# Ranks within the routing parts: a running sum on VectorE and two counting products, in place of one product for each batch and choice

**Profile.** How to read it: one execution, slowest core, us unless ns; L and a number is a source line. 1 busy time by engine, 2 the same in 40 slices (tenths; PEclk the granted TensorE clock), 3 DMA queues, 4 the chain that set the end, 5 groups by cost and what they waited for, 6 DMA issues and landing times.

```text
span 1890.3 us, 36630 instructions
## 1 busy us (share of the span) xinstructions
PE 1837.5 (97%) x10612; PEld 1359.5 (72%) x10613; DVE 1282.1 (68%) x3173; ACT 947.9 (50%) x3625; POOL 541.5 (29%) x721
## 2 busy tenths in 40 slices
PE   6999999999999999999999999999999999999995
PEld 5887888766668888766667888765667888865663
DVE  3777778754467878764567878764466888865456
ACT  4646777622226776732235776642224777652221
POOL 3662212440032332540032232531032332530014
PEclk9999999999999999999999999999999999999998
DMA  6423320256662430246663340236663431136666
GB/s 165 118 84 107 101 101 2 88 133 147 147 159 86 134 116 6 85 121 145 146 161 85 120 142 11 85 87 150 147 166 83 138 116 44 43 96 146 148 167 167
DMA packets 255292, 212.37 MB, mean 112 GB/s; under 512 B 145826, under 2 KB 226420, under 8 KB 255028
## 3 DMA queue, kind: packets, MB, share of 16 engines
q1 hardware_dynamic: 240808, 174.74, 34.1%
q0 software_dynamic: 13952, 35.33, 6.4%
q10 hardware_dynamic: 380, 0.38, 0.1%
HBM read 137.32 MB, written 73.05 MB: 111 GB/s over the span
## 4 chain that ended last, share of the span: by engine, by line
PE 84%; DVE 5%; ACT 4%; issue 2%; DMA 2%; POOL 2%; SPq 0%; POOLq 0%; DVEq 0%; ACTq 0%
PE ps L937 24%; PE ps L963 13%; PE ps L816 11%; PE ps L903 9%; PE ps L879 5%; PE ps L848 4%; PE ps L868 4%; ACT parena L1288 3%; PE ps L824 3%; PE ps L798 2%; PE ps L931 2%; PE ps L836 1%; PE ps L780 1%; PE ps L742 1%; PE ps L895 1%
## 5 line engine op out<-in xcount | busy, mean ns | idle before, releaser
L937 PE MATMUL ps<-arena,xeT 128*128 x1120 | 509.5, 594 | 0.0
L1288 ACT ACTIVATE parena<-ps,nmax 112x112 f32<-112x112 f32 x1024 | 344.7, 385 | 98.9 <-DVE nmax L1637 98.9
L937 PEld LDWEIGHTS ps<-arena,xeT 128*128 128x128 f32 x1120 | 210.7, 191 | 192.8 <-issue 186.8
L591 POOL TENSOR_TENSOR qk<-qk,rope 128x448 f32<-128x448 f32 x128 | 146.4, 1144 | 546.1 <-DVE rope L1620 546.0
L1337 ACT ACTIVATE parena<-ps,er 128x512 f32<-128x512 f32 x140 | 96.2, 687 | 374.9 <-PE ps L937 374.9
L816 PE MATMUL ps<-xnT,wqk_s 128*128 128x224 f32 x1280 | 273.5, 357 | 0.0
L570 POOL DMA_INDIRECT y_in<-sorted_y,pos x114 | 111.1, 975 | 498.5 <-DMA sorted_y<-tarena 396.4
L1288 ACT ACTIVATION_READ_ACCUMULATOR parena<-ps,nmax 112x1 f32 x1024 | 244.7, 239 | 0.0
L903 PE MATMUL ps<-wo_s,oT 128*112 128x256 f32 x1024 | 237.9, 385 | 1.4 <-issue 1.4
L816 PEld LDWEIGHTS ps<-xnT,wqk_s 128*128 128x128 f32 x1280 | 233.7, 192 | 2.9
L1913 DVE SCALAR_TENSOR_TENSOR parena<-parena,ps 128x512 f32<-128x512 f32 x140 | 96.1, 687 | 181.3 <-ACT parena L1337 181.2
(11 more groups left out here) (207 smaller groups left out, 2778.1 us busy)
## 6 DMA issues: line engine op xcount, KB each, us to landing
sorted_y<-tarena SPq DMA_DIRECT2D x140, 128.0 KB
xe<-sorted_x SPq DMA_DIRECT2D x132, 130.0 KB, 2.5
arena<-in_L_ffn_wg_dram SPq DMA_DIRECT2D x32, 512.0 KB, 3.8
arena<-in_L_ffn_wu_dram SPq DMA_DIRECT2D x32, 512.0 KB, 4.7
arena<-in_L_ffn_wd_dram SPq DMA_DIRECT2D x32, 512.0 KB, 5.6
hid_d<-tarena SPq DMA_DIRECT2D x240, 64.0 KB
tarena<-hid_d SPq DMA_DIRECT2D x60, 256.0 KB, 2.8
hid_d<-parena SPq DMA_DIRECT2D x240, 64.0 KB
```

Source lines behind the costliest of these rows:

```text
L591: pool.tensor_tensor(q, q, rope[m % 2][:, :], ALU.add).then_inc(g_rope, 1)
L937: last = pe.matmul(ps[:, bank, :], xeT[u][:, k, :], w[:, bass.ds(e * 1024 + k * 512, 512)], start=(k == 0), stop=(k == KD - 1))
L1288: last = act.activation(prob[:, n, :], ps[0:S, bank, h * S:h * S + S], ACT.Exp, bias=nmax[:, b % 2, n:n + 1], scale=SCALE, accum_out=rsum[ ...
```

**Timings so far.**

| what | value |
|---|---|
| median of 3 runs | 1892.55 us (1889.13 to 1894.59) |
| the profiled execution | 1892.13 us, its span 1890.3 us |
| PE busy | 1837.5 us, 97% of the span |
| DVE busy | 1282.1 us, 68% |
| ACT (ScalarE) busy | 947.9 us, 50% |
| POOL busy | 541.5 us, 29% |
| chain that ended last, by engine | PE 84%, DVE 5%, ACT 4%, issue 2%, DMA 2%, POOL 2% |
| granted clock of TensorE, mean | 0.993 |

**Task.**

```python
logits = x @ wr                          # x: 16 x 112 rows, 8 experts
probs = jax.nn.softmax(logits, axis=-1)
topv, topi = jax.lax.top_k(probs, K)     # K = 2
topv = topv / jnp.sum(topv, axis=-1, keepdims=True)
comb = jnp.sum(jax.nn.one_hot(topi, E, dtype=x.dtype) * topv[..., None], axis=-2)
for e in range(E):
    h = silu(x @ wg[e]) * (x @ wu[e])
    out = out + comb[..., e:e + 1] * (h @ wd[e])
```

**Modification.** The one-hot matrix is written in bf16 with the choices innermost, with a column of zeros before and after them. A scan on VectorE (state times `goes` plus the one-hot value) makes the running sum over the choices; `goes` is 0 at the first column of each expert, which starts the sum anew, and 1 elsewhere. The two products then take the running sum without (`before`) and with (`up_to`) the choice itself, against a matrix that is 1 for rows at or after one's own and the strict triangle of before. Over all 112 rows the two matrices sum to ones. The copy of the one-hot matrix to bf16 goes; `places` reads the bf16 one. Six memsets on VectorE set up `goes` once.

```diff
-        oh_b = [sb(f"oh_b{h}", [S, (z - a) * TOPK + 2, E], BF16) for h, (a, z) in enumerate(PARTS)]
+        hot_b, runs_b, goes_b = ([sb(f"{n}{h}", [S, E, (z - a) * TOPK + 2], BF16) for h, (a, z) in enumerate(PARTS)]
+                                 for n in ("hot_b", "runs_b", "goes_b"))
...
-                pool.memset(oh_b[h][:, :, :], 0.0).then_inc(z_ready, 1)
+                pool.memset(hot_b[h][:, :, :], 0.0).then_inc(z_ready, 1)
...
-                    hot = oh_b[h][:, :, :].rearrange("p a e -> p (a e)")
-                    pe.matmul(ps[0:S, bank, RANKS:RANKS + out_w], ones_b[:, :], hot[:, 0:out_w], start=True, stop=False)
-                    for n in range(2, N + 1):
-                        pe.matmul(ps[0:S, bank, RANKS + n * E:RANKS + out_w], ones_b[:, :], hot[:, E:E + out_w - n * E],
-                                  start=False, stop=False)
-                    pe.matmul(ps[0:S, bank, RANKS:RANKS + out_w], low_b[:, :], hot[:, E:E + out_w], start=False, stop=True).then_inc(p_rt, 1)
+                    before, up_to = (runs_b[h][:, :, n:n + N + 1].rearrange("p e a -> p a e") for n in range(2))
+                    ranks = ps[0:S, bank, RANKS:RANKS + out_w].rearrange("p (a e) -> p a e", e=E)
+                    pe.matmul(ranks, rest_b[:, :], before, start=True, stop=False)
+                    pe.matmul(ranks, low_b[:, :], up_to, start=False, stop=True).then_inc(p_rt, 1)
...
-                    hot = hot_all[:, 0:N * E].rearrange("p (a e) -> p a e", e=E)
+                    hot = hot_b[h][:, :, 1:N + 1].rearrange("p e a -> p a e")
...
-                    step(dve.tensor_copy(oh_b[h][:, 1:N + 1, :], hot))
+                    runs, goes, ones = (t[h][:, :, :].rearrange("p e a -> p (e a)") for t in (runs_b, goes_b, hot_b))
+                    step(dve.tensor_tensor_scan(runs, goes, ones, 0.0, ALU.mult, ALU.add))
...
+                for h in range(NPART):
+                    starts(dve.memset(goes_b[h][:, :, :], 1.0))
+                    starts(dve.memset(goes_b[h][:, :, 0:1], 0.0))
```

More of the change, by code:

```diff
@@ L57 @@
 C_LOW = C_SIN + S
-C_ONE = C_LOW + S
-C_E = C_ONE + 128
+C_REST = C_LOW + S
+C_E = C_REST + S
 C_M = C_E + E
@@ L88, in constants @@
     c[0:S, C_LOW:C_LOW + S] = t[:, None] < t[None, :]
-    c[:, C_ONE:C_ONE + 128] = 1.0
+    c[0:S, C_REST:C_REST + S] = t[:, None] >= t[None, :]
     c[:, C_E:C_E + E] = np.arange(E)
@@ L208, in xattn_ffn @@
         low_b = sb("low_b", [S, S], BF16)
-        ones_b = sb("ones_b", [S, S], BF16)
+        rest_b = sb("rest_b", [S, S], BF16)
         ln1T = sb("ln1T", [128, L + 1, KD])
@@ L219, in xattn_ffn @@
         at[0] = 0
-        route = sb("route", [S, (4 * PN * TOPK + 1) * E + PN * TOPK])
+        route = sb("route", [S, (3 * PN * TOPK + 1) * E + PN * TOPK])
         def route_part(width):
@@ L225, in route_part @@
             return route[:, at[0] - width:at[0]]
-        hot_all, jump_all, mask_all = (route_part(PN * TOPK * E) for _ in range(3))
+        jump_all, mask_all = (route_part(PN * TOPK * E) for _ in range(2))
         rank_all = route_part((PN * TOPK + 1) * E)
         idxf_all = route_part(PN * TOPK)
-        oh_b = [sb(f"oh_b{h}", [S, (z - a) * TOPK + 2, E], BF16) for h, (a, z) in enumerate(PARTS)]
+        hot_b, runs_b, goes_b = ([sb(f"{n}{h}", [S, E, (z - a) * TOPK + 2], BF16) for h, (a, z) in enumerate(PARTS)]
+                                 for n in ("hot_b", "runs_b", "goes_b"))
         cnt = sb("cnt", [S, E, MA])
@@ L295, in xattn_ffn @@
         dv, dm, dx, passed = sem("dv"), sem("dm"), sem("dx"), sem("passed")
+        d_start = sem("d_start")
         g_eps, g_r1, g_r2, g_rope = (sem(n) for n in ("g_eps", "g_r1", "g_r2", "g_rope"))
@@ L1209, in make_bf16 @@
                 act.activation(low_b[:, :], cst[0:S, C_LOW:C_LOW + S], ACT.Copy).then_inc(c_bf, 1)
-                act.activation(ones_b[:, :], cst[0:S, C_ONE:C_ONE + S], ACT.Copy).then_inc(c_bf, 1)
+                act.activation(rest_b[:, :], cst[0:S, C_REST:C_REST + S], ACT.Copy).then_inc(c_bf, 1)
             def copy_hq(b):
@@ L2021, in _ @@
             turns = Steps(dve, dv, 0)
+            starts = Steps(dve, d_start, 0)
             for i in range(-4, B):
```

**Outcome.** New time over old: 1.0015, so close to no change.

With the change the kernel took 1895.0 us (median of 28 runs, 1891.71 to 1897.84) against 1892.5 us (28 runs, 1887.87 to 1896.08). The ratio is 1.0015, 95% interval 1.0009 to 1.0021: slower by 0.15%, about 2.8 us, where 3 us less were forecast.

The account below looks back on a forecast made before the run. TensorE was taken to bound the kernel where the change acts. The terms summed to 0.5 to 1.0 us a layer, about 3 us over four layers off 1892.55 us: 1889.7 us predicted, range 1885.5 to 1894.0.

Parts of the forecast that it names:

- The counting products of the first part: First part, TensorE: 17 of 19 products go, taking 0.75 to 0.85 us off, of which 0.5 to 0.8 us passes on.
- The longer one-hot work of the first part costs nothing: First part, VectorE: scan replaces cast, maybe some 0.2 us longer, but VectorE idles 0.97 us right after, awaiting the exponentials.
- The second part saves nothing: Second part: seven products go, saving nothing, as TensorE waits 0.62 us for VectorE's scaling just behind them.
- The third part gives 0 to 0.25 us: Third part: five products take 0.24 us on the chain; a scan longer than the cast gives part back.
- The six memsets cost nothing: Setup on VectorE: six memsets run once, at most some 1 us, where VectorE has idle time.
- The strongest way to end slower: Scan and strided bf16 reads take over 1 us, delaying scaling and third part's products: 1.5 us a layer more, 1898.5 us.

**Why the prediction was wrong.**

The main cause of the 0.15%: VectorE comes later at two places, TensorE loses more by waiting there than the fewer products give, and its granted clock is at half speed more often behind the second of these waits. The same products matched in both traces show how much. Over the four layers 1.9 us were gained behind the counting products of the first part. Lost were 2.1 us ahead of that part's softmax scaling (0.7 us in each of layers 1 to 3) and 2.8 us up to the scaling of the second part, where TensorE's wait grew from 0.50 to 0.92 us. Right behind it the clock was at half speed for 3.4 us in four of four layers, where before it was in one of four: eight products took 3.19 us in place of 1.72, and 4.6 us more were lost. That is the profiled run. Over 30 runs the mean clock was 0.9922, against 0.9942 in 31 runs before, and in those 31 a run took 1.6 us more for each 0.001 that its clock was lower; so the clock alone is worth some 3.2 us, an estimate, and is the largest term.

Which part of the change brings this about is shown in part. The only piece that was slower by itself is a pair of collisions of VectorE and GpSimd, a scatter held up behind a scaling and a rotation behind an addition: the kernel before with 0.2 us of VectorE work put in, and all its products kept, had both and was 0.21% slower (interval 0.07 to 0.36%). With the change in the first part alone, and a float32 multiply that keeps GpSimd's scatters in their old order, the wait was 0.50 us, the clock 0.9939 against 0.9940, and the kernel took 1886.94 us against 1890.39, faster by 0.17%. With the change in the second and third part alone, and neither the second scatter nor the rotation held up, TensorE waited 0.90 us and the kernel was not slower (ratio 0.9994, interval 0.9984 to 1.0005). So the longer one-hot work of the second part is shown to lengthen the wait, and not shown to cost time by itself.

Point by point:

- *The counting products of the first part: 0.75 to 0.85 us less, 0.5 to 0.8 of it passed on.* What follows them starts 0.5 us earlier in every layer, the low end of what was to pass on. The mechanism was right and the saving too large: from the first of them to the product behind them 1.12 us passed before and 0.61 us after, 0.51 us less, as the two that remain start 0.24 us apart, not 0.05.
- *The longer one-hot work of the first part costs nothing, since VectorE idles 0.97 us behind it.* This step failed. The idle time was layer 0's, and it was used for all four. In layers 1 to 3 VectorE adds in the outputs of the layer before at this place as well; in layer 1 of the kernel before the cast ended 0.14 us ahead of the reciprocal that begins the scaling, and no idle time was shown there. The work grew from 0.59 to 1.32 us, by more than the 0.2 us allowed, as the strided bf16 write took 0.79 us and not 0.31; 0.7 us were lost in each of these three layers, more than the 0.5 us that the products gave.
- *The second part saves nothing, since TensorE waits behind its products anyway.* It saved nothing, but it was put at nothing, and this is the other step that failed: the wait (0.62 us of the weight load, 0.51 us of the products) was read as a cushion, and what feeds it was not costed. Two things made it longer. Written and scanned, the one-hot matrix of this part took 0.28 us more, between two row maxima; with the change in the second and third part alone, and neither of the two collisions told next, the wait was 0.90 us and the products came 0.2 to 0.4 us later. And a multiply that took 0.09 us more put GpSimd's second scatter behind VectorE's scaling, 1.86 us in place of 0.96, and later VectorE's rotation behind a GpSimd addition, 1.35 us in place of 0.62. The kernel before with 0.2 us of VectorE work put in at that place showed the same two collisions and a wait of 0.62 us of the products, which came 0.4 us later.
- *The granted clock* had no place in the sum. It was 1.00 in every stretch that was read, all in layer 0; the half-speed stretch of layer 2 was already in the trace of before. Each costs 1.4 to 1.6 us, half of what the whole change was forecast to gain.
- *The third part gives 0 to 0.25 us.* From its first counting product to the product behind them 0.18 us passed in place of 0.34, 0.16 us less in every layer.
- *The six memsets cost nothing.* They took 0.6 us in all. In every kernel that has two to six of them TensorE gained 1.3 us on the kernel before between 100 and 280 us; that gain was not forecast, and without it the kernel would have lost more.
- *The strongest way to end slower, scan and strides over 1 us, 1.5 us a layer.* The direction was right, and the work did take 1.32 us, by the strided write more than by the strided reads. The price was not: 0.7 us in three layers. Writing the one-hot matrix without strides took 0.48 us off in the first part and left the kernel at 1894.26 us, no faster, with a mean clock of 0.9917.

What stays open is what decides whether the clock falls. Between 50 us and the last 20 us of a run its half-speed stretches all stood at the wait for the sorted rows in the second part's stretch, in every trace. But five more products there, which cut TensorE's idle time from 1.34 to 0.61 us, left the mean clock at 0.9924. The Trainium skill, page "TensorE: Matmul & The Clock Gate", Part 1, says that a monitor of how busy the array has been sets its clock; the places where it fell agree with that, the mean of the ten runs with those products does not show it. And with the change in the second and third part alone TensorE waited 0.90 us or more, and the clock behind it was at full speed, in all four layers of the profiled run; over twelve runs its mean was 0.0009 lower without a time that could be told from before.

**What to carry to other kernels.**

Read the idle time behind a lengthened piece of work in every layer, not only in the first one, which here lacked some of the work. A stretch where the bounding engine already waits is not free of risk: what feeds its wait must be costed, and in the profiled run of the change the granted clock halved in four of four layers behind a wait that had grown by 0.42 us. Where GpSimd issues DMAs or computes beside VectorE, look at which of the two starts first at each overlap; where the margin was 0.03 us, as here, 0.09 us more work on VectorE turned it.

**What the hardware showed that was not expected.**

- The order of start decided these overlaps of VectorE and GpSimd: a scatter issued 0.03 us ahead of a 1.09 us multiply took 0.96 us, 0.06 us behind it 1.86 us. In the first 120 us of the kernel before, a `tensor_scalar` on two rows of 112, started 0.04 us behind a GpSimd addition, took 2.37 us, through three GpSimd instructions in a row. After the change, with six memsets 20 us ahead, it took 0.37 us at that place, and TensorE came there 0.86 us earlier; by 280 us, still ahead of the routing, this had grown to 1.33 us. The same 1.33 us appear, within 0.02 us, in all six kernels with two to six of the memsets, and not in the one with none, where the `tensor_scalar` took 2.36 us. That is a gain of the change that nobody had aimed at; no run has the memsets alone.

```profile
115.19 0.65 POOL L539 TENSOR_TENSOR arena<-arena 128x224 f32<-128x224 f32 x1
115.23 2.37 DVE L1534 TENSOR_SCALAR arena<-arena 2x112 f32<-2x112 f32 x1
...
115.81 0.63 POOL L545 TENSOR_TENSOR arena<-x_sb,arena 112x256 f32<-112x256 f32 x1
116.41 1.12 POOL L591 TENSOR_TENSOR qk<-qk,rope 128x448 f32<-128x448 f32 x1
```

- A bf16 write of 144 elements a row at a stride of 40 bytes took 0.79 us, without strides 0.31 us.
- The scan took 0.29 us for 64 elements a row and 0.49 us for 160, about 2.1 ns an element: (0.492 - 0.292) us over 96 elements.
